# Copies of the query halves issued from ScalarE's queue, a value addition one head earlier, the last couple in head 8

### What does this kernel compute?

```python
latent = jnp.einsum('bnh,rh->bnr', hidden_states, basis_w)            # rank 64
head_mats = core[None, :, :] / float(nh) + centered                   # 12 heads, 64 x 64
scores = jnp.einsum('bnr,hrs,bms->bhnm', latent, head_mats, latent) / math.sqrt(float(r))
probs = jax.nn.softmax(scores, axis=-1)
v = jnp.einsum('bnh,oh->bno', hidden_states, value_w) + value_b
ctx = jnp.einsum('bhnm,bhmd->bhnd', probs, v)
h = h + ctx
```

### What was edited?

The four copies of a couple's high half are issued by ScalarE's queue instead of SyncE's: between the two exponentials of the head in whose slot the couple stands, and in the prologue right behind each query. The last couple moves from head 9 to head 8. The second value addition on VectorE moves from the beginning of head 7 to the later part of head 6. To make room, the aggregation `post_moments` moves from head 7 to 8, and the three normalisations from heads 6, 7, 8 to heads 7, 8, 8.

```diff
-NORM_SLOT = {6: 0, 7: 1, 8: 2}
+NORM_SLOT = {7: (0,), 8: (1, 2)}
...
-COUPLE_SLOT = {0: 0, 1: 1, 3: 2, 5: 3, 7: 4, 9: 5}
+COUPLE_SLOT = {0: 0, 1: 1, 3: 2, 5: 3, 7: 4, 8: 5}
...
             # SyncE, spread_couple
-                sp.wait_ge(q_hi_ready, COUPLES * i + k + 1)
-                for h, rows in ((a, slice(0, RANK)), (b, slice(RANK, 128))):
-                    for to in (slice(0, RANK), slice(RANK, 128)):
-                        sp.dma_start(q_hi[to, p, head(h)].bitcast(F32), q_couple[rows, k % 2, :].bitcast(F32)).then_inc(q_hi_in[k % 2], 16)
...
             # ScalarE
+            def spread_couple(i, p, k):
+
+                a, b = 2 * k, 2 * k + 1
+                act.wait_ge(q_hi_ready, COUPLES * i + k + 1)
+                for h, rows in ((a, slice(0, RANK)), (b, slice(RANK, 128))):
+                    for to in (slice(0, RANK), slice(RANK, 128)):
+                        act.dma_start(q_hi[to, p, head(h)].bitcast(F32), q_couple[rows, k % 2, :].bitcast(F32)).then_inc(q_hi_in[k % 2], 16)
...
-            def exponentials(i, h, slot, free):
+            def exponentials(i, h, slot, free, spread_after=None):
...
                 for half, (a, b) in enumerate(HALVES):
+                    if half and spread_after:
+                        spread_couple(*spread_after)
                     act.wait_ge(t_mm, 2 * (HEADS * i + h) + half + 1)
...
                 for k in range(COUPLES):
                     query(0, k)
+                    spread_couple(0, 0, k)
...
-                    exponentials(i, h, (group % 2) * GROUP + h % GROUP, not isinstance(i, int) or GROUPS * i + h // GROUP >= 2)
+                    exponentials(i, h, (group % 2) * GROUP + h % GROUP, not isinstance(i, int) or GROUPS * i + h // GROUP >= 2,
+                                 (i + 1, 1 - p, COUPLE_SLOT[h]) if front and h in COUPLE_SLOT else None)
...
             # VectorE, body
-                    if front and h == 7:
-                        value(i + 1, 1 - p, 1)
...
+                    if post and h == 8:
+                        post_moments(i - 1)
                     if h == 8:
                         sums_inverse(i, 0)
...
                     if front and h in PAIRS_AFTER:
                         maximum(i + 1, 1 - p, PAIRS_AFTER[h])
+                    if front and h == 6:
+                        value(i + 1, 1 - p, 1)
...
-                    if post and h == 7:
-                        post_moments(i - 1)
                     if prep and h in NORM_SLOT:
-                        layernorm(i + 2, p, NORM_SLOT[h])
+                        for t in NORM_SLOT[h]:
+                            layernorm(i + 2, p, t)
```

### Where does the old version spend its time?

The page is one execution under the profiler, slowest core; times in us unless marked ns, Lnnn a source line. Parts: engine busy times, 40 slices in busy tenths (PEclk is TensorE's granted clock), DMA queues, the critical chain, the costliest instruction groups (busy, mean ns, idle before and its releaser), DMA issues. The chain is left out here.

```text
span 1296.3 us, 26622 instructions
## 1 busy us (share of the span) xinstructions
PE 1009.4 (78%) x7372; PEld 842.5 (65%) x7373; DVE 776.8 (60%) x2088; ACT 576.9 (45%) x1177; POOL 353.4 (27%) x657
## 2 busy tenths in 40 slices
PE   1659884587998999999999999518999999999300
PEld 1659883366777777777777777306888887888200
DVE  3569996454666767677777665326444544445355
ACT  0057871144555556556555655315444444444100
POOL 2112212000033223333333333651222222222322
PEclk9978996588999999999999999757999999999655
DMA  8460002335344334444444432124211111111287
GB/s 190 90 161 19 19 22 61 77 74 163 97 117 105 97 97 107 116 110 108 110 116 106 112 94 74 34 70 130 59 56 56 52 55 57 52 53 40 58 232 206
DMA packets 117863, 118.26 MB, mean 91 GB/s; under 512 B 19263, under 2 KB 108660, under 8 KB 117808
## 3 DMA queue, kind: packets, MB, share of 16 engines
q1 hardware_dynamic: 98956, 90.90, 27.6%
q0 software_dynamic: 11008, 20.76, 5.3%
q10 hardware_dynamic: 7844, 5.92, 1.8%
HBM read 49.53 MB, written 28.51 MB: 60 GB/s over the span
## 5 line engine op out<-in xcount | busy, mean ns | idle before, releaser
L1197 DVE TENSOR_REDUCE row_max<-ps_s 128x2 f32<-128x648 f32 x248 | 201.1, 811 | 132.2 <-PE ps_s L1473 130.4
L1035 ACT ACTIVATE probs<-ps_t 108x512 f32<-108x512 f32 (+1 forms) x384 | 201.0, 574 | 57.1 <-PE ps_t L1499 52.2
L1498 PE MATMUL ps_t<-q_lo,lat_one 128*108 128x324 f32 (+2 forms) x768 | 200.1, 298 | 3.3 <-DMA q_lo<-max_rows 1.9
L1499 PE MATMUL ps_t<-q_hi,lat_t 128*108 128x324 f32 (+2 forms) x768 | 189.2, 288 | 0.0
L1473 PE MATMUL ps_s<-lat_q,q_hi 128*128 128x324 f32 x481 | 132.6, 355 | 38.2 <-DMA q_hi<-q_couple 36.7
L1808 POOL DMA_INDIRECT results<-result,goal_int x88 | 86.5, 983 | 247.6 <-DVE result L1949 220.7
L1498 PEld LDWEIGHTS ps_t<-q_lo,lat_one 128*108 128x108 f32 x768 | 135.6, 177 | 7.8 <-issue 4.1
L1499 PEld LDWEIGHTS ps_t<-q_hi,lat_t 128*108 128x108 f32 x768 | 135.9, 177 | 1.5 <-issue 0.2
L1473 PEld LDWEIGHTS ps_s<-lat_q,q_hi 128*128 128x128 f32 x481 | 80.6, 195 | 78.0 <-DVE row_max L1197 26.3
L952 POOL TENSOR_TENSOR h_back<-h_back,scaled 128x192 f32<-128x192 f32 x48 | 28.7, 598 | 361.5 <-DVE scaled L1214 242.1
L2042 PE MATMUL ps_y<-w_both,hT_hi 128*128 x352 | 114.3, 381 | 5.8 <-issue 3.5
(11 more groups left out here) (267 smaller groups left out, 2246.3 us busy)
## 6 DMA issues: line engine op xcount, KB each, us to landing
q_hi<-q_couple SPq DMA_DIRECT2D x384, 81.0 KB
lines<-in_x SPq DMA_DIRECT2D x8, 1176.0 KB
rows<-rows_by_expert SPq DMA_DIRECT2D x88, 96.5 KB, 1.9
q_lo<-q_lo SPq DMA_DIRECT2D x96, 81.0 KB
part<-results SPq DMA_DIRECT2D x32, 147.0 KB
w_raw<-in_L_ffn_w SPq DMA_DIRECT2D x1, 3072.0 KB, 14.0
w_raw<-in_L_ffn_w SPq DMA_DIRECT2D x2, 1536.0 KB, 13.5
part<-results SPq DMA_DIRECT2D x16, 192.0 KB
```

What stands on the lines that cost most here:

```text
L1035: act.activation(probs[:, slot, a:b], ps_t[0:KEYS, a:b], ACT.Exp, scale=SCORE_SCALE).then_inc(probs_ready, 1)
L1197: dve.tensor_reduce(row_max[:, p, 2 * j:2 * j + chunks], src[:, :].rearrange("p (c m) -> p c m", c=2)[:, 0:chunks, 0:N], AX, ALU.max).then ...
L1498: pe.matmul(ps_t[0:KEYS, a:b], lat_one[:, p, keys], q_lo[:, p, queries], start=True, stop=False)
L1499: mm = pe.matmul(ps_t[0:KEYS, a:b], lat_t[:, p, keys], q_hi[:, p, queries], start=False, stop=True)
```

### How fast was the old version?

| what | value |
|---|---|
| median of 3 runs | 1298.1 us (1294.11 to 1301.84) |
| the profiled execution | 1298.03 us, span 1296.3 us |
| PE busy over the span | 1009.4 us (78%) |
| DVE busy | 776.8 us (60%) |
| ACT busy | 576.9 us (45%) |
| 455 to 490 us, one image: PE, DVE, ACT busy | 32.23, 24.16, 20.45 us of 35 |

### What did the forecast say?

TensorE was taken to set the attention stage's pace: 4 us of stalls against 2.9 gained an image, net 1.1, some 16 us over 15 images, less 2 us or so in the prologue, giving 1311 us (1286 to 1332).

### Did it help?

The edit cost 7.5% of the run time.

The changed kernel takes 1391.9 us (median of 4 runs, 1387.34 to 1401.67) against 1296.16 us before on the same chip: a ratio of 1.0749, with a 95% interval of 1.0707 to 1.0792. It is about 96 us slower; the forecast had 1311 us. The profiled execution is the slowest of the four, so its span lies some 10 us above the median's.

What follows compares the result with a forecast made beforehand.

Steps and rivals of the forecast that it cites:

- The stalls: Attention heads 1, 3, 5 and 7: TensorE waits about 1 us each for the second exponential, 4 us an image.
- 2 us in the prologue: Prologue: two queues now work side by side, saving 2 us or so.
- The slack: Short heads: TensorE needs the second exponential 1.93 us after its second half of scores starts; it ends after 2.9 us.
- TensorE's own work taken as constant: Attention stage: the sum counts only stalls and removed waits, with no term for TensorE's clock or busy time.
- The gain: Attention stage: waits for copies and second value addition nearly all go, 2.9 us an image, at best about 43 us.
- a net of some 14: Whole kernel: stalls against removed waits, net 1.1 us an image, some 16 us over 15 images, less 2 in the prologue.
- The strongest way out: Attention stage: issues overlap the activation, later heads absorb delay, half the stalls remain, about 1285 us; faster given 0.24.

### Why the forecast had the direction and missed the size

**The main cause.** The kernel is 96 us slower because four DMA issues now stand in ScalarE's queue between the two exponentials of a head. They take 2.4 to 3.0 us in most heads (3.99 us in one); the second exponential starts that much late, and TensorE, which may overwrite the second part of the scores only then, waits and then runs at half clock for a while. In the profiles that is 69.9 us of waits where there were 1.4, and 54.3 us more of TensorE's busy time for the same matmuls. With the copies back on SyncE and all else of the change kept, the kernel took 1286.2 us, 0.7% under the kernel before; with only the issuer changed it took 1470.5 us. With three useless activations (2.4 us) in the issues' place and the copies on SyncE it took 1396.8 us: the late exponential alone does it, not the DMAs.

**The stalls, foreseen.** The forecast was 1311 us: four stalls of 1 us an image, 60 us over 15 images, less 43 us of waits that the change removes and 2 us in the prologue. The direction and the main mechanism, the exponential held up behind the issues, were right. The trace has 69.9 us in 58 waits against 1.4 us in 5 before. Their pattern differs: in one image, head 2 waits 2.08 us, head 6 1.42 us and head 8 0.80 us. Head 2 is worse because heads 0 and 1 both carry a couple and ScalarE comes to head 1 late; head 4 does not wait in that image because TensorE is then at half clock and arrives later itself. The slack was a little overrated too. The forecast measured it between two matmuls of 324 columns, but the second part of a head starts with the piece of 136 columns ahead of it. In the kernel before, with the first exponential at 461.46, that is:

```profile
463.19 0.24 PE L1498 MATMUL ps_t<-q_lo,lat_one 128*108 128x136 f32 x1
```

So 1.73 us lie between the start of the first exponential and the next need, not 1.93. With 1.73 the same sum gives 1.2 us a stall and 70 us over 15 images, beside the 69.9 measured; that the total fits so well is partly luck, for the single stalls lie between none and 3.0 us.

**The step that failed: TensorE's own work taken as constant.** The sum had waits alone and put nothing down for the clock. After the 2.08 us stall the granted clock fell from 1.00 to 0.50, the lower of its two levels (1.2 of 2.4 GHz), for some 10 us. Such a fall came about once an image, each time beside a stall of 1.8 us or more, and over 420 us of the stage the clock was 0.91 against 1.00. The same 7372 matmuls took 1063.7 us of busy time against 1011.1 with the copies on SyncE: 52.6 us, nearly as much as the waits. 68.4 + 52.6 - 4.9 us (fewer waits for the copies) make the 116.1 us between the two profiled spans. That the clock follows from the waits is shown by one more run: with TensorE repeating part of its scores where it would wait, some 36 us of extra matmuls, the clock was 0.99 and the kernel 19 us faster (1373.1 us). The two parts don't simply add, for half clock also lengthens the heads and so hides some waiting: in that run, added work and remaining waits together were 79 us (36 + 42.9), more than the 69.9 us of waits at the lower clock.

**The gain, half of what was said.** The removed waits were put at 43 us. Those for the copies fell from 36.7 to 9.1 us and those for the second value addition from 14.8 to none, 42.4 us. But 13.3 us of waits for row maxima and 7.9 us for normalised rows stand in the profile after, which the forecast did not look for, so that 21 us are left of the 42. The first was there before, hidden: the same matmul in head 10 waited 1.34 us for the copies and would have waited 0.87 us for VectorE's maxima anyway, and with only the issuer changed and the old order kept these waits are 14.3 us as well. The second comes from two normalisations instead of one on VectorE in head 8. With the copies on SyncE some 9 us of time were gained. Taken together, the waits alone grew by 47 us (68.5 more for the exponentials, 21.2 less elsewhere) where the forecast had a net of some 14, and the clock's 54 us came on top. Of what the forecast missed, the clock is the largest part (54 us), then the gain (22), then the stalls (9).

**The strongest way out did not happen.** The forecast let later heads absorb half of the stalls. The issues do run beside the first exponential (both start at 502.48 in one head, and in another the issues 0.12 us later), but hardly any stall is absorbed: 58 waits stand in the trace, about four an image. The loss starts somewhere between two issues and four; three were not tried. With two of the four copies on ScalarE (1.1 to 1.4 us of issuing in most heads) the waits were 10.0 us, the clock 1.00 and the time 1288.7 us, the same within the intervals as with none.

The Trainium skill, page "DMA: Bandwidth & Descriptors", section "Issuing engines are not separate DMA queues", says that several issuing engines save only the sequencer's time for initiating a DMA, which it calls "usually small relative to the DMA itself". What was moved here is just that time, 0.6 to 0.7 us per issue. This case does not show it small beside its DMA: in the kernel before, the four issues of one couple ended at 511.67 us and TensorE, waiting for their data, went on at 513.30, 1.6 us later. And it is not small in front of an exponential of 0.57 us whose result TensorE needs 1.7 us after the first one starts.

### What carries over to other kernels?

Before DMA issues move to an engine that computes, take the issue time from the timeline (here 0.6 to 0.7 us each, more in a few heads) and compare the sum with the distance to the next instruction of that engine that somebody needs; in this kernel the issues cost nearly nothing below that distance, and above it each stall was paid. Where TensorE sets the pace, price a stall of 1 to 2 us also by what the granted clock does behind it: here it added 53 us to 68 us of waits. Undo one half of a two-part change first: the reordering alone was a gain of 0.7% that the moved queue buried. And before a wait is counted as a gain, look at what else the same instruction needs: of 1.34 us for the copies, 0.4 us were to be had.

### What did the runs show of the hardware that was not expected?

- Ten stalls of 1.8 to 3.0 us, in a stage in which TensorE was busy 360 of 420 us, went with falls of the granted clock to 0.50 for some 7 or 10 us each. In the kernel with only the issuer changed, the clock fell three times an image, twice beside pairs of shorter waits (1.36 and 0.93 us, 1.11 and 0.46 us), and its mean from 320 to 740 us was 0.86.
- The length of a stall alone does not settle it: one of 2.03 us in the kernel with the repeated matmuls (until 412.04) and one of 1.90 us in the kernel with the useless activations (until 356.76) were followed by a clock of 1.00. What decides was not tried.
- More matmuls made the kernel faster: 300 repeated ones, 36 us at full clock, took 19 us off the time and raised the clock of the stage from 0.91 to 0.99.
- Four issues of copies of 81 KB took mostly 2.4 us on SyncE (median 2.42) and 2.41 to 2.98 us on ScalarE (median 2.61), and two took 1.1 to 1.4 us on either; on both queues a few took longer, up to 3.99 us for four. The activation that was dispatched ahead of them ran on meanwhile.
